# First pair of heads set up chunk by chunk in a one-core attention and expert kernel, with its own table of steps; weights' low parts on VectorE; ScalarE, GpSimd and SyncE unrolled

## The chip, the core and the metric

The kernel runs on one core of one Trainium2 chip. A time is the device time of one execution in microseconds (us); the kernel before takes 803.6 us, the median of three runs (803.44 to 805.21). PE is the tensor engine, DVE the vector engine, ACT the scalar engine, POOL GpSimd and SP the engine that issues most of the DMAs.

## What is computed

One layer over 2048 tokens of width 128 in fp32: causal attention with 16 heads of 64, keys and values through a latent of 128, then a residual and a layernorm, then 8 experts of which each token uses two, a residual and a layernorm.

```python
latent_kv = x @ w_kv_down
kv = latent_kv @ w_kv_up
k, v = (kv[..., :HD], kv[..., HD:])
q = (x @ w_q).reshape(Bx, Tx, N_HEAD, HEAD_SIZE)
att = jnp.einsum('bqhd,bkhd->bhqk', q, k) * HEAD_SIZE ** (-0.5)
att = jnp.where(causal, att, -jnp.inf)
att = jax.nn.softmax(att, axis=-1)
y = jnp.einsum('bhqk,bkhd->bqhd', att, v).reshape(Bx, Tx, HD) @ w_out
...
x = _layernorm(x + attention(x))
x = _layernorm(x + experts(x))
```

## The kernel before

**Numbers in two parts.** The kernel keeps an fp32 value as a high and a low fp16 part and makes a product of three matmuls (`mm3`, lines 490 to 492: high by high, high by low, low by high). Whatever PE leaves in a PSUM bank is therefore read twice: ACT copies the high part out (line 829), and behind it DVE computes what is left, the low part (line 954). The weights are treated in the same way: ACT writes the high part (line 781, whose function serves all weights), and for the big weights of all heads POOL writes the low part with two instructions each (lines 1301 and 1303), in three thirds of 128x1024 (q, k and v).

**Units and steps.** The 16 heads are 8 pairs. A head's scores are 36 units, in the order of its four chunks of 512 queries; a unit has 512 columns, but 256 where two narrow blocks at the diagonal stand alone, so its second unit has 256. The pairs make 576 units, and the program has a step for each. In step n PE issues the score of unit n+1 (lines 588, 590 and 591), a first group of work if the step has one, the product of unit n-1's probabilities with v (`pv_hi`, lines 605 and 609), a second group, the product for unit n-2 with the probabilities' low part (`pv_lo`, line 619), and what groups are left. ACT takes the exponential of each score (line 839) and POOL the low part of each probability tile (line 1310, `prob_lo`). The text numbers steps over the whole program: head 1 of the first pair begins with unit 36, the next pair with unit 72.

**Work.** The groups prepare what later scores need; they take turns in four PSUM banks, and PE waits at a bank until DVE (or the reader) has left it. A `qk` is one chunk of 512 tokens of the next pair's q or k (an `mm3`); eight chunks make `pair_qk`. A `v` is half of one head's v. A `max` is one tile of 128 queries by up to 512 keys of a score in high parts alone (line 542), from which DVE takes the row maximum (line 1003 at the diagonal, with the mask, line 1006 elsewhere, a reduction of a half's maxima in line 1024); a head has 40 of them, in ten groups of four, and every third group or so is a diagonal one. A `row` transposes a half's 8 maxima (line 548), DVE scales them (line 1016) and a DMA copies them as one further row into the operands of the scores. A `turn` transposes a chunk of a pair's output (line 553), behind DVE's reciprocal and normalisation (lines 1035 and 1042).

**Operands.** PE reads scores' and maxima's operands from `ops`, and every second maximum from a second copy of k, the twin (`oT` for the first head, `w1T` and `w2T` later). SP copies them there from `pair_qk` with three DMAs for the maxima (lines 417 to 419) and three for the scores (lines 424 to 426). SP is in order: for the next pair's head 0 it waits for the last k chunk and for the last score of head 0.

**What orders the work.** A table gives the steps of a pair, the same for each: groups of maxima from step 9 of a head on, every third step; rows at steps 20 and 40 of a head; the two halves of v at 6 and 7; q and k chunks at steps 13 to 34 of head 0, every third; turns at four steps of head 1:

```python
FIRST_MAX, APART = 9, 3
ROW_AT = (20, 40)
V_AT = (6, 7)
QK_AT = (13, 16, 19, 22, 25, 28, 31, 34)
TURNS = (13, 19, 31, 41)
```

The first pair has nobody to prepare it, so a set-up comes ahead of the steps: all four x chunks transposed, then q, latent and k of chunks 0 and 1, then of 2 and 3, two halves of v, and 24 maxima of head 0 with the first row. SP lays out both halves of `pair_qk`, each when its q and k chunks are complete, and the maxima read what it laid out. The other 16 maxima and the second row of head 0 stand in steps 0 to 5. After the set-up ACT splits the big weights' three thirds. PE and DVE are written out step by step over all pairs already; ACT, POOL and SP loop over seven pairs.

Of the kernel before, what the change touches and what calls it, by code (L numbers as in the profile page):

```python
# [16 lines left out]
F32 = mybir.dt.float32  # L17
# [6 lines left out]
P = 128  # L24
# [47 lines left out]
CONSTS = 9  # L72
WORK_BANKS = 4

# [14 lines left out]
LO_ON_POOL, _due = [], 0  # L89
for _i in [*range(NU), *range(NU)]:  # L90
    _due += tiles_of(_i) * (POOL_SHARE[_i >= FIRST_MAX])
    LO_ON_POOL.append(_due >= 50 * tiles_of(_i))
    if LO_ON_POOL[-1]:
        _due -= 100 * tiles_of(_i)


def lo_count(n):

    pairs, i = divmod(n, UB)
    mine = [on == LO_ON_POOL[i] for on in LO_ON_POOL]  # L100
    return LO_ON_POOL[i], pairs * sum(mine) + sum(mine[:i + 1])


def pair_work(last):

    steps = [[] for _ in range(UB + LEAD)]
    for phase in range(2):
        if last and phase:
            break
        at, head = phase * NU, 1 - phase  # L110
        steps[at + V_AT[0]].append(("v", head, 0))
        steps[at + V_AT[1]].append(("v", head, 1))
        for k, (t, g) in enumerate(MAXES):
            steps[at + FIRST_MAX + APART * (k // BATCH)].append(("max", head, t, g, k))
        for half in range(2):
            steps[at + ROW_AT[half]].append(("row", head, half))
    if last:
        for i in range(2 * BLOCKS // TPC):
            steps[NU + 3 + 4 * i].append(("experts", i))
        steps[NU + 33].append(("gate",))  # L120
    else:
        for i, n in enumerate(QK_AT):
            steps[n].append(("qk", "qk"[i // NCH], i % NCH))
    for c, n in enumerate(TURNS):
        steps[NU + n].insert(0, ("turn", c))
    return steps


SPLIT = ("x", "latent", "qk", "v", "turn", "experts", "gate")
# [7 lines left out]
def number(groups, after=()):  # L137

    before = [item for row in after for item in row]
    k, s = len(before), sum(item.work[0] in SPLIT for item in before)  # L140
    maxima = list(before[-1].maxima) if before else [0] * WORK_BANKS
    out = []
    for group in groups:
        row = []
        for w in group:
            if w[0] == "max":
                maxima[k % WORK_BANKS] = k // WORK_BANKS + 1
            row.append(Item(k, s, w, k % WORK_BANKS, k // WORK_BANKS, tuple(maxima)))
            k += 1
            s += w[0] in SPLIT  # L150
        out.append(row)
    return out


def groups(row):

    out = []
    for item in row:
        if item.work[0] == "max" and item.work[4] % BATCH:
            out[-1].append(item)  # L160
        else:
            out.append([item])
    return out
# [5 lines left out]
def is_first(w):  # L169

    return w[-1] == "first"


def place(steps, *work):

    return next(item for row in steps for item in row if item.work[:len(work)] == work)


_pair = pair_work(False)

EARLY = sum(t < NT // 2 for t, _ in MAXES)
BEFORE_ROW = BATCH
SET_UP = EARLY + BEFORE_ROW + 2 * BATCH
_first = [("max", 0, t, g, i, "first") for i, (t, g) in enumerate(MAXES)]
_half = [[[(kind, *what, g)] for kind, what in (("qk", "q"), ("latent", ""), ("qk", "k")) for g in (half, half + 1)]
         for half in range(0, NCH, 2)]
SETUP_STEPS = number([[("x", g)] for g in range(NCH)] + _half[0] + _half[1]
                     + [[("v", 0, 0)], [("v", 0, 1)]] + [[w] for w in _first[:EARLY + BEFORE_ROW] + [("row", 0, 0, "first")] + _first[EARLY + BEFORE_ROW:SET_UP]])
_lead = [_first[SET_UP + n * BATCH:SET_UP + (n + 1) * BATCH] for n in range(LEAD)]
_lead[(len(MAXES) - SET_UP) // BATCH + 1] = [("row", 0, 1, "first")]  # L190
LEAD_STEPS = number([_lead[n] + _pair[n] for n in range(LEAD)], SETUP_STEPS)
BODY_STEPS = number([_pair[n] + (_pair[n - UB] if n >= UB else []) for n in range(LEAD, UB + LEAD)],
                    SETUP_STEPS + LEAD_STEPS)
LAST_STEPS = number(pair_work(True)[LEAD:], SETUP_STEPS + LEAD_STEPS)
_body = [item for row in BODY_STEPS for item in row]
BODY_N = len(_body)
BODY_S = sum(item.work[0] in SPLIT for item in _body)
BODY_BANK = [sum(item.bank == b for item in _body) for b in range(WORK_BANKS)]

ALL_BANK = [(PAIRS - 1) * BODY_BANK[b] + sum(item.bank == b for row in SETUP_STEPS + LEAD_STEPS + LAST_STEPS for item in row)  # L200
            for b in range(WORK_BANKS)]
# [40 lines left out]
def closes(n, end=2 * UB):  # L242

    if not (0 <= n < end and opens(n + 1)):
        return None
    head, c, _, _ = unit(n)
    return head, c, head * NCH + c + n // UB * ACCS


def block_kernel(nc, x, w_kv_down, w_kv_up, w_q, w_out, W1, b1, W2, b2, Wg, bg, out):  # L250
    with ExitStack() as ctx:
# [7 lines left out]
        score_bank, work_bank, acc_bank = bank[0:2], bank[2:2 + WORK_BANKS], bank[2 + WORK_BANKS:8]  # L259
# [35 lines left out]

        fill = prob[:, 0, 0:2 * P].rearrange("p (v c) -> p v c", c=P)
# [50 lines left out]
        scaled_w = sem("scaled_w")  # L347
# [4 lines left out]
        work_free = [sem(f"work_free{b}") for b in range(WORK_BANKS)]  # L352
        for_max = [sem(f"for_max{h}") for h in range(2)]
        for_score = [sem(f"for_score{h}") for h in range(2)]
        for_max_early, for_score_early = sem("for_max_early"), sem("for_score_early")
# [4 lines left out]
        lo_dve, lo_pool = sem("lo_dve"), sem("lo_pool")  # L360
# [36 lines left out]

        block = ctx.enter_context(nc.Block())
# [3 lines left out]
        def _(sp):  # L402
            for g in range(NCH):
                sp.dma_start(x_sb[:, g * TPC:(g + 1) * TPC, :],
                             x[0, g * CH:(g + 1) * CH, :].rearrange("(t p) c -> p t c", p=P)).then_inc(in_x[g], DMA)
            sp.dma_start(raw_q, w_q).then_inc(in_w, DMA)
            sp.dma_start(raw_kv, w_kv_up).then_inc(in_w, DMA)
# [4 lines left out]
                .then_inc(in_small, DMA)  # L412

            def lay_out_for_max(h, max_sem, twin, cols=slice(0, T)):

                r = slice(h * HD, (h + 1) * HD)
                sp.dma_start(ops[h][0:HD, QA:KA + 1:2, cols], pair_qk[r, 0:3:2, cols]).then_inc(max_sem, DMA)
                sp.dma_start(ops[h][HD:P, QA, cols], pair_qk[r, 0, cols]).then_inc(max_sem, DMA)
                sp.dma_start(twin[HD:P, cols], pair_qk[r, 2, cols]).then_inc(max_sem, DMA)

            def lay_out_for_score(h, score_sem, cols=slice(0, T)):

                r = slice(h * HD, (h + 1) * HD)
                sp.dma_start(ops[h][HD:P, KA, cols], pair_qk[r, 3, cols]).then_inc(score_sem, DMA)
                sp.dma_start(ops[h][0:HD, QB, cols], pair_qk[r, 1, cols]).then_inc(score_sem, DMA)
                sp.dma_start(ops[h][0:HD, KBS, cols], pair_qk[r, 2, cols]).then_inc(score_sem, DMA)
# [14 lines left out]
            for half, steps in enumerate((SETUP_STEPS, LEAD_STEPS)):  # L441
# [3 lines left out]
                if half == 0:  # L445
                    lay_out_for_max(1, for_max[1], k_twin[1])
                    lay_out_for_score(1, for_score[1])
# [910 lines left out]
```

## Time and profile before

| what | value |
|---|---|
| median of three runs | 803.6 us (803.44 to 805.21) |
| the profiled execution | 803.56 us |
| its span, first to last instruction | 801.8 us |
| busy PE / DVE / ACT / POOL | 775.5 / 600.3 / 468.8 / 619.9 us |
| mean granted clock of PE | 0.979 |

Busy is the time in which an engine has an instruction under way; times of a view count from the span's start. The granted clock is a share of PE's full speed, 1.00 for 2.4 GHz and 0.50 for 1.2 GHz. An idle time is put down to the engine whose work ended it.

### The profile page before, as it was taken

The numbers are of one execution on the slowest core, as the hardware profiler recorded it, in microseconds if no ns is written. First come the engines' busy times: TensorE is split into PE (matmuls) and PEld (weight loads), VectorE is DVE, ScalarE is ACT, GpSimd is POOL, SyncE is SP. The second block draws the span as 40 slices with busy tenths as digits, with TensorE's granted clock in tenths as the row PEclk, the third lists the DMA queues.
The fourth block names the chain that finished last, engine by engine and source line by source line (L and its number), as shares of the span: only waits on it lengthen the run. The fifth ranks groups of instructions, "written<-read, shape, count | busy, mean of one in ns | idle before, by whom it ended". The sixth has DMA issues, their size and how long they took to land.

```text
span 801.8 us, 27816 instructions
## 1 busy us (share of the span) xinstructions
PE 775.5 (97%) x11373; PEld 508.6 (63%) x11373; DVE 600.3 (75%) x1556; ACT 468.8 (58%) x811; POOL 619.9 (77%) x632
## 2 busy tenths in 40 slices
PE   6899999999999999999999999999999999889996
PEld 2255666566656665666566656665666678767774
DVE  4878787878787868687868786878687733686887
ACT  4346666665666666656665666666656683234553
POOL 6778899889989898899799889988999993113443
PEclk9789999999999999999999999999999999989999
DMA  4620404040404040404041304120423300000000
GB/s 145 134 62 2 95 2 104 2 94 2 104 2 94 2 104 3 93 13 93 2 95 27 79 2 94 41 65 8 88 52 76 102 3 2 2 2 2 15 14 27
DMA packets 18796, 39.00 MB, mean 49 GB/s; under 512 B 2720, under 2 KB 10304, under 8 KB 18560
## 3 DMA queue, kind: packets, MB, share of 16 engines
q1 hardware_dynamic: 16624, 35.68, 20.1%
q8 instruction: 89, 1.46, 0.7%
q10 hardware_dynamic: 2064, 1.70, 0.7%
q14 instruction: 19, 0.16, 0.1%
HBM read 5.53 MB, written 1.05 MB: 8 GB/s over the span
## 4 chain that ended last, share of the span: by engine, by line
PE 74%; issue 12%; POOL 8%; DVE 2%; DMA 1%; POOLq 0%; ACT 0%; DVEq 0%; ACTq 0%
PE bank L591 14%; PE bank L588 14%; PE bank L542 10%; PE bank L605 10%; PE bank L609 8%; PE bank L619 8%; POOL prob_lo L1330 4%; POOL prob_lo L1310 4%; PE bank L490 2%; PE bank L491 2%; PE bank L492 2%; PE bank L590 2%; PE bank L553 2%; DVE part_max L1006 1%; DMA ops<-max_rows 1%
## 5 line engine op out<-in xcount | busy, mean ns | idle before, releaser
L1310 POOL TENSOR_TENSOR prob_lo<-prob 128x512 f16<-128x512 f32 (+1 forms) x576 | 556.2, 993 | 72.0 <-ACT prob L839 69.5
L839 ACT ACTIVATE prob<-bank 128x512 f32<-128x512 f32 (+1 forms) x576 | 328.8, 573 | 227.9 <-PE bank L591 216.8
L1006 DVE TENSOR_REDUCE part_max<-bank 128x1 f32<-128x512 f32 x384 | 238.2, 682 | 50.7 <-PE bank L542 49.0
L588 PE MATMUL bank<-ops 128*128 128x512 f16 (+3 forms) x640 | 222.7, 348 | 0.2 <-DMA ops<-max_rows 0.2
L591 PE MATMUL bank<-ops 96*128 96x512 f16 (+3 forms) x640 | 220.9, 350 | 0.0
L605 PEld LDWEIGHTS bank<-v_ext,prob 128*128 128x128 bf16 x2176 | 128.1, 98 | 114.7 <-issue 33.9
L605 PE MATMUL bank<-v_ext,prob 128*128 128x65 f16 x2176 | 162.1, 194 | 0.7 <-ACT prob L839 0.7
L619 PE MATMUL bank<-v_ext,prob_lo 128*128 128x65 f16 x2176 | 160.2, 194 | 1.0 <-POOL prob_lo L1310 0.9
L609 PE MATMUL bank<-v_ext,prob 128*128 128x64 f16 x2176 | 160.4, 193 | 0.0
L1003 DVE CUSTOM_DVE_ANT_0 bank<-bank,wide_max 128x128 f32<-128x128 f32 (+3 forms) x256 | 117.9, 522 | 14.1 <-PE bank L542 12.5
L619 PEld LDWEIGHTS bank<-v_ext,prob_lo 128*128 128x128 f16 x2176 | 105.0, 98 | 1.4 <-POOL prob_lo L1310 1.3
L609 PEld LDWEIGHTS bank<-v_ext,prob 128*128 128x128 bf16 x2176 | 105.4, 98 | 0.0
L1330 POOL TENSOR_TENSOR prob_lo<-prob 128x512 f16<-128x512 f32 x32 | 36.7, 1146 | 88.9 <-ACT prob L906 88.9
L542 PE MATMUL bank<-ops 64*128 64x512 f16 (+1 forms) x320 | 92.0, 359 | 1.7 <-DVE part_max L1006 0.8
L591 PEld LDWEIGHTS bank<-ops 96*128 96x128 f16 x640 | 62.2, 97 | 12.9 <-issue 0.4
L588 PEld LDWEIGHTS bank<-ops 128*128 128x128 f16 x640 | 62.9, 98 | 1.5 <-ACT prob L839 0.8
L906 ACT ACTIVATE prob<-bank,b1T 128x512 f32<-128x512 f32 x64 | 42.6, 687 | 35.4 <-PE bank L492 35.4
L542 PEld LDWEIGHTS bank<-ops 64*128 64x128 f16 x320 | 19.4, 94 | 63.2 <-issue 53.7
L590 PE MATMUL bank<-ident,wide_max 128*128 128x128 f16 x256 | 56.2, 219 | 0.0
L954 DVE SCALAR_TENSOR_TENSOR pair_qk<-bank,pair_qk 128x512 f16<-128x512 f32 x64 | 43.9, 687 | 9.9 <-ACT pair_qk L829 9.5
L490 PE MATMUL bank<-w2T,prob 128*128 128x128 f16 x256 | 45.6, 222 | 2.2 <-DVE ops L1200 1.7
L492 PE MATMUL bank<-w2T,prob_lo 128*128 128x128 f16 x256 | 45.6, 222 | 0.0
(165 smaller groups left out, 1179.8 us busy)
## 6 DMA issues: line engine op xcount, KB each, us to landing
ops<-pair_qk SPq DMA_DIRECT2D x62, 256.0 KB, 4.3
ops<-pair_qk SPq DMA_DIRECT2D x15, 512.0 KB, 4.6
w2T<-pair_qk SPq DMA_DIRECT2D x8, 256.0 KB, 5.7
w1T<-pair_qk SPq DMA_DIRECT2D x7, 256.0 KB, 5.8
w_cur<-w_all ACTq DMA_DIRECT2D x7, 192.0 KB, 4.7
x_sb<-in_L_attn_x_dram SPq DMA_DIRECT2D x4, 256.0 KB, 4.4
oT<-in_L_attn_w_kv_up_dram SPq DMA_DIRECT2D x1, 1024.0 KB, 8.4
ops<-pair_qk SPq DMA_DIRECT2D x8, 128.0 KB, 2.9
```

The lines of the kernel that those rows point to most:

```text
L542: last = nc.tensor.matmul(dst[:, 0:n], ops[h][r, QA, t * P:(t + 1) * P], keys[r, g * CH:g * CH + n], start=True, stop=True)
L588: nc.tensor.matmul(part, ops[h][:, KA, keys], ops[h][:, QA, qs], start=True, stop=False)
L590: nc.tensor.matmul(part[:, 0:P], mask_qk[:, CH - P:CH], ident16[:, :], start=False, stop=False)
L591: last = nc.tensor.matmul(part, ops[h][0:KB, KBS, keys], ops[h][0:KB, QB, qs], start=False, stop=True)
L605: nc.tensor.matmul(acc_of(c)[:, j, :], hi_of(prob[:, n % RING, cols]), v_ext[h][:, kb, 0:VW], start=fresh, stop=False, skip_group_check=True)
L609: nc.tensor.matmul(acc_of(c)[:, j, 0:HD], hi_of(prob[:, n % RING, cols]), v_ext[h][:, kb, VW:VX], start=False, stop=False, skip_group_chec ...
L619: last = nc.tensor.matmul(acc_of(c)[:, j, :], prob_lo[:, n % RING, at + (j - j0) * P:at + (j - j0 + 1) * P], v_ext[h][:, kb, 0:VW], start= ...
L839: nc.scalar.activation(prob[:, n % RING, 0:width], score_bank[n % 2][:, 0:width], ACT.Exp).then_inc(exps, 1)
L1003: ins = nc.vector.tensor_tensor_reduce(src[:, 0:n], src[:, 0:n], mask_qk[:, CH - n:CH], 1.0, NEG, ALU.add, ALU.max, accum_out=part_max[:, ...
L1006: ins = nc.vector.tensor_reduce(part_max[:, t, g:g + 1], src[:, 0:n], AX.X, ALU.max)
L1310: nc.gpsimd.tensor_tensor(prob_lo[:, n % RING, 0:width], src, hi_of(src), ALU.subtract).then_inc(lo_pool, 1)
L1330: nc.gpsimd.tensor_tensor(prob_lo[:, i % HID_RING, :], src, hi_of(src), ALU.subtract).then_inc(hid_lo_pool, 1)
```

## The change

The set-up goes chunk by chunk, and its projections may use the four banks of the scores and accumulators too (eight in all; `number` counts them). Its first 20 maxima read `pair_qk` itself, as do the even ones up to 38; SP copies only what else is read, chunk 0 and 1 first. For six of the eight q and k chunks ACT makes a second copy, in fp32 (line 829 of the changed kernel), and POOL computes the low part from it (line 1310); the two others keep DVE's. Head 0 has 16 maxima in the set-up and a row of 8 tiles; the other 24 go to steps 0, 2, 4, 6, 8 and 10, and the rows of tiles 8 to 11 and 12 to 15 to steps 5 and 14. Tables of their own place the first pair's maxima and rows, and the chunks of the second pair's q and k at steps 22 to 43. The big weights' raw values are asked for behind four small loads; ACT splits them within the set-up, and DVE writes the low parts in steps 1, 3 and 5. The engines ACT, POOL and SP are written out over all 576 units, and DVE sets to zero a part of the operands that POOL did.

```diff
-            sp.dma_start(raw_q, w_q).then_inc(in_w, DMA)
-            sp.dma_start(raw_kv, w_kv_up).then_inc(in_w, DMA)
             sp.dma_start(wg_raw, Wg).then_inc(in_small, DMA)
...
+            sp.dma_start(raw_q, w_q).then_inc(in_w, DMA)
+            sp.dma_start(raw_kv, w_kv_up).then_inc(in_w, DMA)
...
+SETUP_LO_ON_POOL = (("q", 1), ("k", 1), ("q", 2), ("k", 2), ("q", 3), ("k", 3))
+FIRST_DIRECT = 20
+FIRST_MAX_AT = (0, 2, 4, 6, 8, 10)
+FIRST_ROWS_AT = ((5, 8), (14, 12))
+MAX_AT = {0: (15, 17, 19, 21, 24, 27, 30, 33, 36, 39), 1: (13, 16, 18, 21, 24, 26, 29, 32, 34, 37)}
+MAX_ROW_AT = {0: (23, 42), 1: (22, 40)}
+FIRST_V_AT = (11, 12)
+SECOND_QK_AT = (22, 25, 28, 31, 34, 37, 40, 43)
...
+SETUP_ORDER = [[("x", 0)], [("x", 1)], [("latent", 0)], [("qk", 0, "q", 0)], [("qk", 0, "k", 0)], [("latent", 1)],
+               [max_of(0, 0, i) for i in range(4)], [("x", 2)], [("qk", 0, "q", 1)], [("qk", 0, "k", 1)],
+               [max_of(0, 0, i) for i in range(4, 8)], [("latent", 2)], [("x", 3)], [("qk", 0, "q", 2)],
+               [max_of(0, 0, i) for i in range(8, 12)], [("qk", 0, "k", 2)], [("latent", 3)], [("qk", 0, "q", 3)],
+               [("row", 0, 0, 0, NT // 2)], [("v", 0, 0, 0)], [max_of(0, 0, i) for i in range(12, 16)],
+               [("qk", 0, "k", 3)], [("v", 0, 0, 1)]]
...
+                    if p + h == 0 and (i < FIRST_DIRECT or i % 2 == 0):
+                        wait_hi(pe, "qk", 0, "q", t // TPC)
+                        wait_hi(pe, "qk", 0, "k", g)
+                        r, queries, keys = slice(0, HD), pair_qk[:, 0, :], pair_qk[:, 2, :]
...
+                if kind == "qk" and p == 0 and (which, g) in SETUP_LO_ON_POOL:
+                    nc.scalar.activation(first_scaled[:, SETUP_LO_ON_POOL.index((which, g)), :], src, ACT.Copy, scale=scale) \
+                        .then_inc(work_free[item.bank], 1)
...
+            wait_hi(sp, "qk", 0, "k", 1)
+            sp.dma_start(k_twin_first[HD:P, half[0]], pair_qk[rows, 2, half[0]]).then_inc(for_max[0], DMA)
...
+            sp.wait_ge(first_lo, 2)
+            sp.dma_start(ops[0][rows, QA:KA + 1, half[0]], pair_qk[rows, 0:3, half[0]]).then_inc(for_score_early, DMA)
+            sp.dma_start(ops[0][HD:P, QA:KA + 1:2, half[0]], pair_qk[rows, 0:4:3, half[0]]).then_inc(for_score_early, DMA)
+            sp.dma_start(ops[0][rows, KBS, half[0]], pair_qk[rows, 2, half[0]]).then_inc(for_score_early, DMA)
...
+            for p in range(PAIRS - 1):
+                wait_free(sp, "qk", p + 1, "k", NCH - 1)
+                sp.wait_ge(scores, p * UB + NU)
                 lay_out_for_max(0, for_max[0], k_twin[0])
...
+                if closes(n - LAG - 1):
+                    normalise(n - LAG - 1)
+                if n in (1, 3, 5):
+                    rest_of_weights(n // 2)
...
-                nc.gpsimd.tensor_scalar(src, src, WS, None, ALU.mult).then_inc(scaled_w, 1)
...
+            for i, (which, g) in enumerate(SETUP_LO_ON_POOL):
+                wait_free(pool, "qk", 0, which, g)
+                at, cols = 0 if which == "q" else 2, slice(g * CH, (g + 1) * CH)
+                nc.gpsimd.tensor_tensor(pair_qk[:, at + 1, cols], first_scaled[:, i, :], pair_qk[:, at, cols], ALU.subtract) \
+                    .then_inc(first_lo, 1)
```

What moves is shown at three places. In all of them `bank` is a PSUM bank, and line numbers of the changed kernel differ a little from those of the kernel before. From step 74 to the end PE's instructions stand in the same order in both.

The first place is ACT in the set-up; `oT` as a source holds the raw big weights and as a target the fp32 copies, and `prob` as a source the raw weights of pair 0. Before:

```order
L781 ACTIVATE wd<-prob 128x128
L781 ACTIVATE w_cur<-prob 128x3x128
L829 ACTIVATE xT<-bank 128x512 x4
L829 ACTIVATE pair_qk<-bank 128x512 x2
L829 ACTIVATE latT<-bank 128x512 x2
L829 ACTIVATE pair_qk<-bank 128x512 x4
L829 ACTIVATE latT<-bank 128x512 x2
L829 ACTIVATE pair_qk<-bank 128x512 x2
L829 ACTIVATE v_ext<-bank 128x8x64 x2
L781 ACTIVATE w_all<-oT 128x8x128 x3
```

And now, from the first latent chunk on, as far as the fourth x chunk:

```order
L827 ACTIVATE latT<-bank 128x512
L827 ACTIVATE pair_qk<-bank 128x512 x2
L827 ACTIVATE latT<-bank 128x512
L772 ACTIVATE w_all<-oT 128x8x128
L827 ACTIVATE xT<-bank 128x512
L827 ACTIVATE pair_qk<-bank 128x512
L829 ACTIVATE oT<-bank 128x512
L827 ACTIVATE pair_qk<-bank 128x512
L829 ACTIVATE oT<-bank 128x512
L827 ACTIVATE latT<-bank 128x512
L827 ACTIVATE xT<-bank 128x512
```

The first third of the big weights, `w_all`, stood last and now stands between the second latent chunk and the third x chunk, and each high part of a q or k chunk but the first two has an fp32 copy behind it.

The second place is DVE in the first steps, around steps 1 to 3; only the changed kernel has anything on `w_all` there:

```order
L1023 TENSOR_REDUCE wide_max<-part_max 128x4
L950 SCALAR_TENSOR_TENSOR w_all<-oT,w_all 128x8x128
L1007 TENSOR_REDUCE part_max<-bank 128x1 x4
L1029 RECIPROCAL recip<-bank 128x4
L1015 TENSOR_SCALAR max_rows<-bank 4x128
L1036 TENSOR_TENSOR heads_out<-bank,recip 128x4x64
L950 SCALAR_TENSOR_TENSOR w_all<-oT,w_all 128x8x128
L1007 TENSOR_REDUCE part_max<-bank 128x1 x8
```

These are the last two of the weights' three low parts, with a group of four full maxima between them and two such groups behind; the first of the three stands ahead of them.

The third place is DVE around the last chunk of the next pair's `pair_qk` and the first maxima that read it. Before:

```order
L954 SCALAR_TENSOR_TENSOR pair_qk<-bank,pair_qk 128x512
L1003 ISA bank,part_max<-bank,wide_max 128x128
...
L1024 TENSOR_REDUCE wide_max<-part_max 128x8
L1035 RECIPROCAL recip<-bank 128x4
L1042 TENSOR_TENSOR heads_out<-bank,recip 128x4x64
L1016 TENSOR_SCALAR max_rows<-bank 8x128
L1035 RECIPROCAL recip<-bank 128x4
L1042 TENSOR_TENSOR heads_out<-bank,recip 128x4x64
L954 SCALAR_TENSOR_TENSOR v_ext<-bank,v_ext 128x8x64 x2
L1003 ISA bank,part_max<-bank,wide_max 128x128
```

And now:

```order
L1023 TENSOR_REDUCE wide_max<-part_max 128x8
L1029 RECIPROCAL recip<-bank 128x4
L950 SCALAR_TENSOR_TENSOR pair_qk<-bank,pair_qk 128x512
L1036 TENSOR_TENSOR heads_out<-bank,recip 128x4x64
L1015 TENSOR_SCALAR max_rows<-bank 8x128
L950 SCALAR_TENSOR_TENSOR v_ext<-bank,v_ext 128x8x64 x2
L950 SCALAR_TENSOR_TENSOR pair_qk<-bank,pair_qk 128x512
L1029 RECIPROCAL recip<-bank 128x4
L1036 TENSOR_TENSOR heads_out<-bank,recip 128x4x64
L1004 ISA bank,part_max<-bank,wide_max 128x128
```

The last chunk stood ahead of the last diagonal group of head 1's maxima, the row and both halves of v; it now stands behind them, with a reciprocal and a normalisation between it and the next pair's first maximum.

## Rows read from the trace of the kernel before

**Rows 1.** The page's first line.

```profile
span 801.8 us, 27816 instructions
```

**Rows 2.** Busy by stretch: stretch, length, PE PEld DVE ACT POOL, clock, DMA share, GB/s.

```profile
116.00:193.00 77.00, 77.00 (x1201) 49.41 (x1199) 59.42 (x150) 49.35 (x87) 67.72 (x72) 1.00 0.25 52
```

**Rows 3.** PE in order of time: start, duration (us), engine, line, operation, count.

```profile
36.86 0.61 PE L588 MATMUL bank<-ops 128*128 128x512 f16 x1
...
63.44 0.27 PE L588 MATMUL bank<-ops 128*128 128x256 f16 x1
...
85.44 0.27 PE L588 MATMUL bank<-ops 128*128 128x256 f16 x1
...
122.81 0.27 PE L588 MATMUL bank<-ops 128*128 128x256 f16 x1
```

**Rows 4.** ACT in order of time, in the set-up.

```profile
17.54 1.89 ACT L829 ACTIVATE pair_qk<-bank 128x512 f16<-128x512 f32 x3 [0.21 <-PE bank L492]
...
24.34 2.93 ACT L781 ACTIVATE w_all<-oT 128x1024 f16<-128x1024 f32 x3
```

**Rows 5.** SP's queue in order of time, the raw weights' issue.

```profile
3.50 0.43 SPq L407 DMA_DIRECT2D oT<-in_L_attn_w_kv_up_dram  x1
```

**Rows 6.** DMA issues: count, KB each, median us from issue to landing.

```profile
oT<-in_L_attn_w_kv_up_dram SPq DMA_DIRECT2D x1, 1024.0 KB, 8.4
...
w1T<-pair_qk SPq DMA_DIRECT2D x7, 256.0 KB, 5.8
```

**Rows 7.** DVE in order of time, in the set-up.

```profile
23.78 1.39 DVE L954 SCALAR_TENSOR_TENSOR v_ext<-bank,v_ext 128x512 f16<-128x512 f32 x2
...
26.84 2.47 DVE L1006 TENSOR_REDUCE part_max<-bank 128x1 f32<-128x512 f32 x4
29.23 0.29 DVE L1003 CUSTOM_DVE_ANT_0 bank<-bank,wide_max 128x128 f32<-128x128 f32 x1
...
31.32 2.47 DVE L1006 TENSOR_REDUCE part_max<-bank 128x1 f32<-128x512 f32 x4
```

**Rows 8.** The tile of the output weights: ns min/median/max, first and last start.

```profile
L954 DVE SCALAR_TENSOR_TENSOR wo<-xT,wo x1: 1226/1226/1226, 635.7 to 635.7; 128x1024 f16<-128x1024 f32 x1
```

**Rows 9.** POOL by line, 636.3 to 637.7 us and 116 to 193 us.

```profile
L1310 POOL TENSOR_TENSOR prob_lo<-prob 128x512 f16<-128x512 f32 x1 | 1.6, 1592 | 0.4 <-ACT prob L839 0.4
...
L1310 POOL TENSOR_TENSOR prob_lo<-prob 128x512 f16<-128x512 f32 x64 | 65.0, 1039 | 9.3 <-ACT prob L839 9.0
```

**Rows 10.** PE in order of time, first matmuls of scores, in step order.

```profile
49.55 0.38 PE L588 MATMUL bank<-ops 128*128 128x512 f16 x1
51.11 0.27 PE L588 MATMUL bank<-ops 128*128 128x256 f16 x1
...
72.16 0.38 PE L588 MATMUL bank<-ops 128*128 128x512 f16 x1
73.61 0.38 PE L588 MATMUL bank<-ops 128*128 128x512 f16 x1
74.41 0.38 PE L588 MATMUL bank<-ops 128*128 128x512 f16 x1
75.85 0.38 PE L588 MATMUL bank<-ops 128*128 128x512 f16 x1
```

**Rows 11.** PE in order of time, end of the last k chunk.

```profile
84.13 0.38 PE L492 MATMUL bank<-latT,w_cur 128*128 128x512 f16 x1
```

**Rows 12.** SP's queue in order of time, behind that chunk.

```profile
87.32 2.14 SPq L419 DMA_DIRECT2D w1T<-pair_qk  x1
```

**Rows 13.** Busy time by stretch around the half clocks; columns as in rows 2.

```profile
7.75:11.16 3.41, 1.06 (x6) 0.64 (x7) 2.90 (x5) 1.49 (x3) 3.35 (x3) 1.00 0.85 344
11.16:14.58 3.42, 3.42 (x9) 1.22 (x8) 1.38 (x2) 1.35 (x3) 2.18 (x2) 0.50 0.01 1
24.80:28.20 3.40, 2.17 (x8) 0.58 (x7) 3.40 (x12) 2.47 (x3) 2.64 (x1) 1.00 0.83 190
...
28.20:45.20 17.00, 15.82 (x59) 4.80 (x60) 15.74 (x38) 2.11 (x4) 15.37 (x10) 0.50 0.59 125
```

More of the change, by code:

```diff
@@ L72 @@
 CONSTS = 9
+ROTATING = 4
 WORK_BANKS = 4
+SPLIT = ("x", "latent", "qk", "v", "turn", "experts", "gate")
 DMA = 16
@@ L86 @@
 TURNS = (13, 19, 31, 41)
[L89 to L108, printed above, removed]
-            break
[L110 to L120, printed above, removed]
-    else:
[L122 to L126, printed above, removed]
@@ L129 @@
-SPLIT = ("x", "latent", "qk", "v", "turn", "experts", "gate")
-Item = namedtuple("Item", "number split work bank turn maxima")
[L137 to L145, printed above, removed]
+EARLY = sum(t < NT // 2 for t, _ in MAXES)
+SET_UP = EARLY + BATCH
@@ new lines, in number @@
+def number(setup, steps):
+    k, s, others, turns, out = 0, 0, 0, [0] * (2 * ROTATING), []
+    rotate = 0
+    maxima = [0] * (2 * ROTATING)
+    for n, row in enumerate(setup + steps):
+        items = []
+        for w in row:
+            if n < len(setup) and w[0] in SPLIT and others >= ROTATING:
+                b = ROTATING + others % ROTATING
+                others += 1
+            elif n < len(setup) and w[0] in SPLIT:
+                b = others
+                others += 1
+            else:
+                b = rotate % ROTATING
+                rotate += 1
@@ L166, with row_dmas @@
 MID = next(i for i in range(NU) if UNITS[i][0] == NCH // 2)
[L169 to L201, printed above, removed]
+SETUP_ITEMS, STEP_ITEMS, ALL_BANK = number(SETUP_ORDER, STEPS)
+SETUP_BANK = [sum(item.bank == b for row in SETUP_ITEMS for item in row) for b in range(2 * ROTATING)]
+ROWS = [item.work for row in SETUP_ITEMS + STEP_ITEMS for item in row if item.work[0] == "row"]
+ITEMS = {item.work: item for row in SETUP_ITEMS + STEP_ITEMS for item in row}
+def row_dmas(p, h, last_tile=NT - 1):
+    return sum(w[2] == h and (w[1] < p or w[1] == p and w[3] <= last_tile) for w in ROWS)
 def defer(steps):
@@ L836, in exp @@
+                if kind == "v" and (h, half) == (1, 1) and p < PAIRS - 1:
+                    if p == 0:
+                        act.wait_ge(split_rest, 3)
+                    act.dma_start(w_cur[:, :, :], w_all[:, p + 1, :, :]).then_inc(w_loaded, DMA)
+            def exp(n):
                 width = unit(n)[3]
[L837 to L838 removed]
+                wait(act, pv_done, n - RING + 1)
+                act.wait_ge(scores, n + 1)
@@ new lines, in _ @@
+                    if item.work == ("qk", 0, "q", 2):
+                        split_all(1)
+            split_all(2)
+            for n, row in enumerate([[]] + STEP_ITEMS, -1):
+                for half, later in enumerate(ROW_COPY):
+                    for item in STEP_ITEMS[n - later] if n >= later else []:
+                        if item.work[0] == "row" and (item.work[3] > 0) == half:
+                            row_copy(item.work)
+                if n + 1 < ALL:
+                    exp(n + 1)
+                if n == ALL - NU + 1:
+                    act.wait_ge(wo_in, DMA)
+                    nc.scalar.activation(wo[:, 0, :], wo_raw.rearrange("p j c -> p (j c)"), ACT.Copy, scale=WS) \
+                        .then_inc(wo_hi, 1)
+                for item in row:
+                    if item.work[0] in SPLIT:
+                        do_work(item)
```

536 lines of the change are left out of this document (258 added, 278 removed).

## Prediction

> **What bounds the kernel now.** I read the page first [rows 1]: the span is 801.8 us, and the profiled execution took 803.56 us, which is the median of the runs (803.6); the sum below is made against 803.56. Then the busy times by stretch. In a stretch of two pairs PE is busy for 77.00 of 77.00 us at a granted clock of 1.00, while POOL has 67.72 and DVE 59.42 us [rows 2]: once the loop runs, PE alone sets the pace, and what another engine saves there is worth nothing. A difference can only come from the start, so the third view is PE in order of time. A step n of the program begins on PE with the score of unit n+1. The second unit of every head is 256 columns wide and so is unit 19, which marks three places [rows 3]: the first score stands at 36.86 us, step 18 begins at 63.44, step 36 (head 1) at 85.44, step 72 (next pair) at 122.81.
>
> From step 74 on the two kernels issue the same PE instructions in the same order. At the start of step 72 both have left the same maxima to do (the last four of the next pair's head 0). So the whole difference is how much earlier step 72 begins, if nothing afterwards is slower, and the plan is to lay out the changed kernel up to there by hand from durations of the old one.
>
> **Set-up.** After the change ACT is the engine with the most to do: x, latent, q, k and v are copied by it as before, and six of the eight q and k chunks are copied a second time, in f32, for POOL. One such copy takes 0.63 us, one third of the big weights 0.98 [rows 4]. The first big copy now stands early in ACT's order and needs the raw weights, which were issued at 3.50 us [rows 5] and landed after 8.4 [rows 6], so at 11.9; four small loads now go ahead of them in the same queue, and I take 12.3 (between 11.9 and 13.5, which is 1.6 us of later issue added). From there ACT has 18 copies (11.3 us) and two of the weights (2.0 us), which is 25.6 us without a wait; following each hand-off to PE and DVE in order I find 1.1 us of waits, so the last v copy ends at 26.7. DVE's low part of it takes 0.70 us [rows 7] and ends behind the four maxima ahead of it at 27.7. That matters because score 1 waits for this bank. Score 0 itself can go some 1.5 us before that. Against 36.86 this is about ten microseconds earlier, but with 16 maxima done where the old kernel had finished 20.
>
> **First steps.** From there DVE has no gap. A group of four full maxima costs 2.39 us, one of four diagonal ones with the reduction behind it 2.09, by the starts of the groups [rows 7]. The first step's maxima reach DVE at 28.4. Up to the maximum before the last group DVE does four full groups (9.6), one diagonal with reduction (2.1), the three weight parts, and reciprocal, row and normalisation (0.7). A weight part is 128x1024 from SBUF, as the output weights' low part is: 1226 ns [rows 8], so 3.7 in all. That makes 16.1 us and 44.5. PE is held by the four work banks all this time; it adds 0.7 for the last maximum and its remaining PV, so step 11 begins at 45.2. Now PE is ahead of nobody and sets the pace: a plain step is 0.80 us, one with a q or k chunk 1.45, one with four full maxima 1.44, one with half of v 1.56 [rows 10]. Steps 11 to 17 are seven plain ones (5.6), two halves of v (1.5), a row (0.1), a diagonal (0.5) and a full group (0.65): step 18 begins at 53.6, against 63.44. That is 9.8 us gained.
>
> What was POOL's weight work now stands on DVE, and here a rule speaks against the change. While the output weights' low part ran on DVE, at 635.7 us [rows 8], POOL's operation of that moment took 1592 ns, where one of this size takes 1039 in the pairs' stretch [rows 9]. The Trainium skill says in "SBUF — State Buffer", section "Who interferes with whom", that a DVE instruction with two SBUF inputs and a GpSimd one that reads SBUF take a common port pair by an exclusive lock and that the loser blocks fully; the row agrees. In the sum I use 1226 ns, which was measured beside a working POOL; the lower bound of a further wait is nothing, the upper one a whole POOL operation (1.04 us) for each of three, 3.1 us.
>
> **Steps 18 to 72.** Of 18 to 36 the old kernel made 22.0 us. The new order has one q or k chunk fewer in it (0.65) and a diagonal group for a full one (0.15): 21.2, so step 36 begins at 74.8. DVE's list for the same steps ends some two microseconds ahead of PE's, so PE stays the bound. Of 36 to 72 the old kernel made 37.4. Three chunks (1.95) and one full group (0.65) are moved in here: 40.0, and 114.8 without new waits.
>
> **A new wait.** There is one, at step 49. The last k chunk of the next pair moves from step 34 to 43, the first maxima that read it from 45 to 49, and between the two SP has to copy all of pair_qk's head into place. From the start of the chunk's last matmul to SP's third issue the old kernel took 3.19 us (84.13 to 87.32) [rows 11, 12], and that one lands 5.8 later [rows 6]: 9.0 us. PE has between the same two points only the rest of step 43 (0.3), five plain steps with narrow ones among them (4.1), and a score, a turn and a PV of step 49 (1.1, an estimate: a plain step and some for the turn): 5.5. So PE, which queues everything behind that matmul, stands 3.5 us. The old kernel had nine steps there and never waited. Bounds: 2.5, if the chunks are ready at once, and 4.5, if ACT's row copy is in front of the chunk's copy.
>
> A stand of that length has a second price. After the stretch in which PE was busy for only 1.06 of 3.41 us, the clock was granted at 0.50 for the next 3.42, and again after one with 2.17 of 3.40 at 24.80 [rows 13]. I take one such stretch, 3.4 us at half of 2.4 GHz: 1.7 us (between 0 and 3.4).
>
> The sum: 114.8 + 3.5 + 1.7 = 120.0 for step 72, against 122.81. That is 2.8 us earlier, and **800.8 us**. Unrolling ACT, POOL and SP I cost at nothing: PE was unrolled already and has no idle time at the old loops' edges [rows 2]; if that cover were gone, it would show in the pairs' period. The changed memsets lie before the first hand-off.
>
> **The rivals.** (1) No wait at step 49, because the copies land sooner than they did in [rows 6]: then 3.5 and 1.7 fall away, 795.6 us. For it speaks only that this is the one time that no row copy shares the DMA engines with them; the durations speak against it. (2) The clock falls early. Around 25.4 to 28.1 PE has little but score 0, as it had before the half clock at 28.20 [rows 13]. If it stays at half for some ten microseconds, PE and not DVE sets steps 1 to 5; I find the maxima then 1.5 us late: 802.3. (3) The port lock costs DVE its whole upper bound, 3.1 us: 803.9; with half of it 802.3. (4) Slower: the clock stays at half through steps 0 to 10, as it did before for 17 us from 28.2 on [rows 13]. PE's work there, eleven steps of 0.80 and six groups of 0.5 to 0.64, is 12.2 us at full clock and 24.4 at half, against the 17.0 that DVE needs (28.2 to 45.2): 7.4 us more, 808.2. It decides from the point where PE at half clock needs more than DVE, and where its small gaps keep the clock down; against it speaks that PE at half would then have no gaps, and that the old kernel's clock came back once scores ran densely. That the tables move nothing is excluded by the order.
>
> **How the numbers follow.** The forecast gets 0.40 (799.4 to 802.2 by the bounds of the wait and the clock), (1) 0.15, (2) 0.20, (3) 0.08, (4) 0.12, and 0.05 is left for what I don't see, more of it slow. About 0.2%, 1.6 us, is what a measurement of this kernel can tell from no change; so faster means under 802.0 and slower over 805.2. Faster takes most of the forecast, all of (1) and a little of (2): 0.52. Same takes the rest of the forecast, most of (2) and (3): 0.29. Slower takes (4) and what is unseen: 0.19. The range, 795.5 to 805.0, reaches over (1), (2) and (3) and leaves out (4) and a larger gain.
>
> **What would show it.** Right: score 0 near 26 us and score 1 near 28, DVE without gaps from there to 46, step 18 near 53.6 and step 36 near 74.8, then a gap of 3 to 4 us on PE ahead of the first maxima that read the twin of the next pair (ended by a DMA on pair_qk), a short stretch at half clock behind it, and pairs of the old period from step 72 on. Wrong, if step 18 is later than 56, if that gap is missing, or if the period of later pairs has changed.

## The result and the profile after

The changed kernel takes 808.07 us (median of seven runs, 806.57 to 809.88) against 803.68 for the kernel before (seven runs, 803.29 to 806.41): 1.0051 times as long, 95% interval 1.0038 to 1.0064. The forecast was 800.8 us and faster; it is slower. The profiled execution took 809.12 us.

The page's first line, then PE in order of time at the places of [rows 3] and at score 12, with which step 11 begins (start, duration, what; in brackets the idle time before and what ended it):

```profile
span 806.4 us, 27058 instructions
```

```profile
26.65 0.39 PE L596 MATMUL bank<-ops 128*128 128x512 f16 x1 [0.48 <-ACT oT L829]
...
28.16 0.28 PE L596 MATMUL bank<-ops 128*128 128x256 f16 x1 [0.85 <-DVE v_ext L950]
...
46.30 0.38 PE L596 MATMUL bank<-ops 128*128 128x512 f16 x1
...
54.60 0.27 PE L596 MATMUL bank<-ops 128*128 128x256 f16 x1
...
76.30 0.27 PE L596 MATMUL bank<-ops 128*128 128x256 f16 x1
...
126.80 0.27 PE L596 MATMUL bank<-ops 128*128 128x256 f16 x1
```

The first score stands 10.2 us earlier than in [rows 3], step 18 8.8 and step 36 9.1. Then all of it is given back and more: step 72 begins 4.0 us later, 126.80 against 122.81. From there to the end the changed kernel takes 679.6 us (806.4 less 126.80), the old one 679.0. The loss lies between 76 and 127 us.

SP's queue and PE around step 49. The last k chunk of the next pair ends on PE with the matmul at 86.58:

```profile
88.34 0.62 SPq L431 DMA_DIRECT2D ops<-pair_qk  x1
...
89.65 2.10 SPq L433 DMA_DIRECT2D w1T<-pair_qk  x1
```

```profile
86.58 0.38 PE L495 MATMUL bank<-latT,w_cur 128*128 128x512 f16 x1
...
90.86 0.38 PE L596 MATMUL bank<-ops 128*128 128x512 f16 x1
...
91.85 0.29 PE L619 MATMUL bank<-v_ext,prob 128*128 128x64 f16 x4
96.70 0.26 PE L548 MATMUL bank<-ops 64*128 64x128 f16 x1 [4.56 <-DMA w1T<-pair_qk]
...
97.95 0.50 PE L548 MATMUL bank<-w1T,ops 64*128 64x384 f16 x1 [0.57 <-DVE oT L950]
...
98.59 0.62 PE L596 MATMUL bank<-ops 128*128 128x512 f16 x1
...
100.11 0.62 PE L596 MATMUL bank<-ops 128*128 128x512 f16 x1
...
101.61 0.62 PE L596 MATMUL bank<-ops 128*128 128x512 f16 x1
...
104.21 0.41 PE L596 MATMUL bank<-ops 128*128 128x512 f16 x1
```

PE stands 4.56 us until the twin's copy has landed, 10.1 us behind the chunk, and 0.57 more for the fourth maximum: that one needs the bank of the turn in the same step, and DVE takes the turn's low part only behind the first maximum. From one score to the next (90.86 to 98.59) 7.73 us pass where 1.9 were planned (a plain step, the turn, a group). The three steps behind take 1.52, 1.50 and 2.60 us.

Busy time by stretch, columns as in [rows 2]:

```profile
87.22:90.63 3.41, 3.41 (x61) 2.38 (x59) 1.24 (x4) 2.76 (x5) 2.23 (x3) 1.00 0.30 60
90.63:94.05 3.42, 1.51 (x27) 1.18 (x23) 0.27 (x1) 1.68 (x3) 3.42 (x4) 1.00 1.00 202
94.05:97.46 3.41, 0.69 (x3) 0.14 (x3) 0.46 (x3) 0.00 (x0) 0.39 (x1) 0.50 0.97 208
97.46:100.87 3.41, 2.92 (x21) 1.56 (x22) 2.00 (x7) 0.60 (x1) 0.46 (x1) 0.50 0.35 72
100.87:104.29 3.42, 3.42 (x32) 1.68 (x31) 1.05 (x2) 1.19 (x2) 2.48 (x3) 0.50 0.00 0
104.29:107.70 3.41, 3.41 (x56) 2.49 (x54) 3.33 (x11) 1.45 (x3) 1.80 (x3) 1.00 0.02 5
```

The clock is granted at 0.50 (1.2 GHz) from 94.05 to 104.29, of which 5.7 us lie behind the step with the wait, with PE at work again: three stretches, not the one of the sum.

PE and DVE in step 68, right behind the turn of step 67:

```profile
120.00 0.60 PE L560 MATMUL bank<-ident,heads_out 128*128 128x128 f32 x4
...
120.81 0.38 PE L596 MATMUL bank<-ops 128*128 128x512 f16 x1
...
121.61 0.38 PE L548 MATMUL bank<-ops 64*128 64x512 f16 x1
123.16 0.39 PE L548 MATMUL bank<-w1T,ops 64*128 64x512 f16 x1 [1.17 <-DVE oT L950]
...
123.85 0.27 PE L596 MATMUL bank<-ops 128*128 128x256 f16 x1
```

```profile
121.81 0.69 DVE L1007 TENSOR_REDUCE part_max<-bank 128x1 f32<-128x512 f32 x1 [1.05 <-PE bank L548]
122.42 0.68 DVE L950 SCALAR_TENSOR_TENSOR oT<-bank,oT 128x512 f16<-128x512 f32 x1
```

DVE was idle for 1.05 us and then took the group's first maximum before the turn's low part, although it is this low part that frees the bank for which the fourth maximum waited. The step took 3.04 us, where one with a group takes 1.44 [rows 10]. In the old table no group stands in a turn's step or in the one behind it.

### The profile page after: what moved, and what is told of

Its sections match the earlier page's. It is cut to its first block, busy times and chain, and to the rows that moved or that the text cites. A ratio compares the mean times of both kernels' runs of the same rounds, so it can differ in the third digit from the quotient of the medians.

```text
span 806.4 us, 27058 instructions
## 1 busy us (share of the span) xinstructions
PE 774.9 (96%) x11374; PEld 510.0 (63%) x11374; DVE 602.3 (75%) x1557; ACT 471.1 (58%) x817; POOL 609.8 (76%) x630
## 3 DMA queue, kind: packets, MB, share of 16 engines
HBM read 5.53 MB, written 1.05 MB: 8 GB/s over the span
## 4 chain that ended last, share of the span: by engine, by line
PE 71%; issue 12%; POOL 8%; DVE 4%; DMA 3%; ACT 0%; SPq 0%; POOLq 0%; DVEq 0%; ACTq 0%
PE bank L599 13%; PE bank L596 13%; PE bank L548 10%; PE bank L615 9%; PE bank L628 7%; PE bank L619 7%; POOL prob_lo L1325 4%; POOL prob_lo L1317 4%; PE bank L493 3%; PE bank L494 3%; PE bank L495 3%; DVE part_max L1007 2%; PE bank L598 2%; PE bank L560 1%; DMA w1T<-pair_qk 1%
## 5 line engine op out<-in xcount | busy, mean ns | idle before, releaser
L548 PE MATMUL bank<-ops 64*128 64x128 f16 (+1 forms) x300 | 83.4, 352 | 4.6 <-DMA w1T<-pair_qk 4.6
L548 PEld LDWEIGHTS bank<-ops 64*128 64x128 f16 x300 | 17.7, 94 | 59.5 <-issue 55.7
L493 PE MATMUL bank<-w2T,prob 128*128 128x128 f16 x256 | 45.6, 222 | 2.4 <-DVE ops L1211 1.8
L494 PE MATMUL bank<-w2T,prob 128*128 128x128 f16 x256 | 45.6, 222 | 0.0
```

The lines of the kernel that those rows point to most:

```text
L493: nc.tensor.matmul(dst, stat_hi, mov_hi, start=start, stop=False)
L548: last = nc.tensor.matmul(dst[:, 0:n], queries[r, t * P:(t + 1) * P], keys[r, g * CH:g * CH + n], start=True, stop=True)
```

## The experiments

Each time stands beside the kernel before on the same chip; only ratios are compared. Since the first score of the same set-up comes anywhere from 25.5 to 28.2 us in these profiles, two stretches inside each profile are better measures than a position. Both are differences of starts like those shown above. Where an expectation places a wait at step 21, 22, 29, 39 or 62, it means the score of that number; the text here says score:

| run | ratio, 95% interval | score 1 to 12, us | score 12 to 73, us |
|---|---|---|---|
| changed kernel | 1.0051, 1.0038 to 1.0064 | 18.1 | 80.5 |
| changed kernel again | 1.0051, 1.0031 to 1.0071 | 17.9 | 79.7 |
| chunks four steps earlier | 1.0029, 1.0016 to 1.0042 | 18.2 | 77.8 |
| off the turn | 1.0014, 1.0001 to 1.0027 | 18.4 | 78.7 |
| wait filled | 1.0007, 0.9994 to 1.0020 | 18.4 | 78.0 |
| weights late | 0.9999, 0.9984 to 1.0014 | 16.2 | 80.4 |
| other tables | 0.9984, 0.9968 to 0.9999 | 17.9 | 75.2 |
| both | 0.9970, 0.9954 to 0.9986 | 15.2 | 76.3 |
| spread tables, weights late | 0.9916, 0.9899 to 0.9933 | 15.9 | 72.7 |
| spread tables, weights whole | 0.9941, 0.9924 to 0.9959 | 18.6 | 72.4 |
| three apart, weights late | 0.9914, 0.9893 to 0.9935 | 16.9 | 71.6 |

**Chunks earlier.**

```diff
-SECOND_QK_AT = (22, 25, 28, 31, 34, 37, 40, 43)
+SECOND_QK_AT = (18, 21, 24, 27, 30, 33, 36, 39)
```

> The changed kernel with the second pair's q and k chunks four steps earlier (18 to 39 in place of 22 to 43); nothing else. Theory A (the loss is the wait of the maxima in step 49 for the copies of pair_qk, with the half clock behind it): about 10 us passed from the last chunk's end to the landing; nine plain steps, two halves of v and a turn now lie between them, some 9.7 us, so PE's gap falls from 4.6 us to under 1, the half clock from 94 to 104 us is gone or a single short stretch, and the run takes 801 us (799.5 to 802.5). Theory B (the loss comes with the work added to DVE, the first steps and the engines written out, and the gap would only be filled by another): no change, 807 to 809 us.

Measured: 806.75 us. The wait fell to one of under 1 us (the fourth maximum's) and no half clock stood between 43 and 701 us: from score 50 to 54 PE took 6.0 us, in the changed kernel 13.3. But 4 us were lost ahead of it. Seven of the eight chunks now stood in the step of a group, and such a step and the next together mostly took 0.4 us more; and the score that needs the second row of maxima stood 1.54 us until the row's copy had landed, which was under way together with SP's earlier copies:

```profile
91.89 0.38 PE L596 MATMUL bank<-ops 128*128 128x512 f16 x1 [1.54 <-DMA ops<-max_rows]
```

So theory A is right about the wait and the clock; its time is missed by some 5 us (1.0029 where 801 us would have been 0.997), most of it what B had in mind: the gap was in part filled by others.

**Off the turn.**

```diff
-1: (13, 16, 18, 21, 24, 26, 29, 32, 34, 37)}
+1: (13, 16, 18, 21, 24, 26, 29, 33, 35, 37)}
```

> The changed kernel with two groups of the next pair's maxima one step later: steps 69 and 71 in place of 68 and 70, so that no group stands in the step right behind a turn. Theory A (DVE takes the turn's low part only behind that group's first maximum, and the group's fourth maximum needs the turn's bank): the step that took 3.05 us falls to about 1.5, so 1.5 us less than the changed kernel, 806.5 us; the gap in step 49 stays. Theory B (DVE is late there by its whole list): under 0.5 us, 808 us.

Measured: 805.68 us. The 3.04 us became 0.85 for that step and 1.29 for the next, which now has the group: 2.1 us for the two in place of 3.7. The groups moved back make later steps longer, and by score 75 0.8 us are left of it. So theory A is right about the step, and the trace shows less than its 1.5 us. The ratio fell by 0.0037, 3 us with some 1.5 of uncertainty; what the medians gained beyond the trace is not explained. The wait of step 49 was there as before.

**The wait filled.**

```diff
+                        if (p, h, i) == (1, 0, 0):
+                            for _ in range(18):
+                                nc.tensor.matmul(dst[:, :], wd[:, 0, :], xT[:, 0, 0:CH], start=True, stop=True)
                         if i == (0 if p + h else FIRST_DIRECT + 1):
```

> The changed kernel with 18 matmuls of 512 columns into the bank of the first maximum of the next pair, ahead of its wait for the copies; nothing reads what they write. The wait stays as long, but PE is busy through most of it. Theory A (the half clock from 94 to 104 us follows from the idle PE): granted clock 1.00 through that stretch, the three steps behind the wait 0.8, 0.8 and 1.45 us in place of 1.5, 1.5 and 2.6, so some 2.5 us less, 805.5 us. Theory B (the clock falls there for another reason): the half clock stays and the time is 808 us, or more if the 18 matmuls end later than the copies land.

Measured: 804.73 us. Busy by stretch, and PE at the end of the wait:

```profile
89.98:95.70 5.72, 5.16 (x38) 2.57 (x34) 0.04 (x1) 1.57 (x3) 3.57 (x4) 1.00 1.00 208
95.70:99.00 3.30, 2.51 (x37) 1.53 (x38) 2.47 (x9) 0.78 (x2) 0.30 (x1) 1.00 0.60 124
```

```profile
95.70 0.23 PE L551 MATMUL bank<-ops 64*128 64x128 f16 x1 [0.56 <-DMA w1T<-pair_qk]
```

The copies land as late as ever and the step still takes 7.35 us, but the clock stays at 1.00 and the three steps behind take 0.8, 0.8 and 1.45 in place of 1.52, 1.50 and 2.60: 2.6 us for work that computes nothing, 2.5 by score 73. The half clock follows from the idle PE.

**Only unrolled.**

```diff
-            with act.Fori(0, PAIRS - 1) as p:
+            for p in range(PAIRS - 1):
```

and the same for SP and POOL.

> The kernel before with the loops of ACT, POOL and SP over the pairs written out, nothing else. Theory A (unrolling is worth nothing either way, since PE was written out already and had no gap at the loops' edges): 803.6 us within 0.8. Theory B (longer programs on three engines cost time where they are fetched): slower by 1 us or more, spread over the pairs' starts.

Measured: 805.14 us, 1.0002 (0.9988 to 1.0015). Unrolling is worth nothing that can be measured.

**Weights late.** The edit's main lines; ACT's waits for the parts change with them.

```diff
-                if n in (1, 3, 5):
-                    rest_of_weights(n // 2)
+                if n in (1, 3, 5):
+                    rest_of_weights(n // 2, slice(1, 2))
+                if n in (45, 46, 47):
+                    rest_of_weights(n - 45, slice(2, PAIRS))
```

> The changed kernel with the big weights' low parts cut: in steps 1, 3 and 5 DVE makes only the second pair's (three of 128x128 in place of three of 128x1024), the other six pairs' in steps 45 to 47, where DVE stood idle for 3.7 us; the first pair's, which nobody reads, are left out. Theory A (DVE has no gap from score 1 to step 11, so its 4.4 us for the three parts are on the path): the first maxima behind them come some 3.6 us earlier, step 11 begins 2.5 to 3.5 us earlier until PE's own 12.2 us bind, and nothing of it is lost later: 805 us (804.3 to 805.9 by 808.1 for the changed kernel). Theory B (PE at half clock, or its waits for scores, hold these steps as well): under 1 us, 807 to 808 us.

Measured: 804.15 us. From score 1 to 12 it takes 16.2 us in place of 18.1: theory A, with less than its 2.5 to 3.5 us. The ratio fell by 0.0052, 4.2 us with some 1.6 of uncertainty, twice what this stretch shows; the rest is not explained. What the three parts cost in the changed kernel, DVE in order of time:

```profile
31.37 1.21 DVE L950 SCALAR_TENSOR_TENSOR w_all<-oT,w_all 128x1024 f16<-128x1024 f32 x1
...
34.57 1.99 DVE L950 SCALAR_TENSOR_TENSOR w_all<-oT,w_all 128x1024 f16<-128x1024 f32 x1
...
39.47 1.20 DVE L950 SCALAR_TENSOR_TENSOR w_all<-oT,w_all 128x1024 f16<-128x1024 f32 x1
```

The second took 0.78 more than the others. POOL was at work on five low parts of probabilities from 31.7 on and idle from 38.5 to 41.2, around the third:

```profile
31.72 6.73 POOL L1317 TENSOR_TENSOR prob_lo<-prob 128x512 f16<-128x512 f32 x5 [1.52 <-ACT prob L840]
```

The first and the fourth of those five by themselves:

```profile
31.72 1.76 POOL L1317 TENSOR_TENSOR prob_lo<-prob 128x512 f16<-128x512 f32 x1 [1.52 <-ACT prob L840]
...
35.44 2.02 POOL L1317 TENSOR_TENSOR prob_lo<-prob 128x512 f16<-128x512 f32 x1
```

The other three took 1.04 us, which is what one of this size takes in the pairs' stretch [rows 9]. These two began while DVE had a weight part under way, and ended 0.9 us behind it. DVE's second part began at 34.57, 0.13 us behind POOL's third, and is the only one of DVE's that came second. The Trainium skill's "SBUF — State Buffer", section "Who interferes with whom", has the two engines block each other over a shared port pair; the rows agree, with 0.8 us for DVE in one of three parts.

**Other tables, and both.**

```diff
-MAX_AT = {0: (15, 17, 19, 21, 24, 27, 30, 33, 36, 39), 1: (13, 16, 18, 21, 24, 26, 29, 32, 34, 37)}
-MAX_ROW_AT = {0: (23, 42), 1: (22, 40)}
+MAX_AT = {0: (15, 17, 19, 21, 24, 27, 30, 33, 36, 38), 1: (15, 17, 21, 23, 25, 27, 29, 33, 35, 37)}
+MAX_ROW_AT = {0: (23, 41), 1: (24, 40)}
...
-SECOND_QK_AT = (22, 25, 28, 31, 34, 37, 40, 43)
+SECOND_QK_AT = (18, 20, 22, 25, 28, 31, 34, 37)
```

> The changed kernel with other tables: the second pair's chunks at steps 18, 20, 22 and then each one step behind a group, up to 37; head 1's last group at 38 and its row at 41; the next pair's groups at 51, 53, 57, 59, 61, 63, 65, 69, 71, 73, none in a turn's step or right behind it. Theory A (the 10.5 us over plan between steps 36 and 72 are the wait of 4.6 with its second gap, the half clock behind it, and the groups behind turns): twelve steps with two halves of v, a row and a turn lie between the last chunk and the first maxima, more than the 10 us, so no gap, clock 1.00, and the time is 799 us (797.5 to 801). Theory B (what is moved earlier is paid earlier, as when all chunks stood four steps earlier in the groups' own steps, where each group and chunk cost 0.37 us more): 803 us or more, with the loss in steps 15 to 40.

> Both edits, the cut weights and the other tables. Theory A: the gains add, since one lies before step 11 and the other behind step 36: 796 us (794.5 to 798.5), faster than the kernel before by about 1%. Theory B: the earlier first steps are given back where DVE's list has less room, 799 us or more.

Measured: 802.00 us with the tables alone, 800.87 with both; both are faster than the kernel before, and both miss theory A's time, by 3 and 5 us. The wait of step 49 is gone and the clock stays at 1.00 from 32 us to 698 in the first. But three stretches with groups two steps apart lost some 1 to 2 us each (around scores 22, 39 and 62). The cut weights gained 2.7 us from score 1 to 12 on top of the tables, of which 1.1 went again at scores 49 to 51 (92.4 to 96.3 us), while or right after DVE makes the other pairs' parts (89.8 to 94.2).

**Spread tables.** The tables alone are shown; the cut weights are in it too.

```diff
+MAX_AT = {0: (13, 15, 18, 20, 23, 26, 28, 31, 34, 37), 1: (10, 12, 15, 18, 21, 24, 27, 30, 33, 36)}
+MAX_ROW_AT = {0: (22, 40), 1: (20, 40)}
+FIRST_V_AT = (10, 11)
+SECOND_QK_AT = (16, 19, 21, 24, 27, 29, 32, 35)
```

> The changed kernel with the cut weights (the other pairs' parts now in steps 40, 41 and 44) and tables that spread DVE's work: the first v at 10 and 11, head 1's groups at 13, 15, 18, 20, 23, 26, 28, 31, 34, 37 with a chunk of the second pair one step behind eight of them (16 to 35), rows at 22 and 40, and the next pair's groups at 46, 48, 51 and on every third step, which is nearly the old pattern. Theory A (what the run with both edits still lost, 0.9 us at step 22, 0.9 at step 39 and 1.4 around step 62, were groups too close for DVE): 797.3 us (796 to 799). Theory B (PE has to wait for DVE somewhere in any order, since DVE has as much to do in these steps as PE): 800 to 801 us, with the waits at other steps.

Measured: 796.33 us (795.47 to 798.33), against 803.34 for the kernel before: 0.9916 of it, theory A within its range, 7.0 us faster than the kernel before and, by the ratios, some 11 faster than the changed one. The page's first line and PE at score 73:

```profile
span 792.7 us, 27062 instructions
```

```profile
116.30 0.27 PE L596 MATMUL bank<-ops 128*128 128x256 f16 x1
```

Step 72 begins 6.5 us earlier than in [rows 3] and 10.5 earlier than in the changed kernel. Two waits for DVE of 1.2 us are left, each of which makes its interval some 1.5 us longer, at scores 21 and 29, where groups stand two steps apart with a chunk between.

**The wait in the old kernel.**

```diff
-QK_AT = (13, 16, 19, 22, 25, 28, 31, 34)
+QK_AT = (19, 22, 25, 28, 31, 34, 37, 40)
```

> The kernel before with every pair's chunks of q and k six steps later (19 to 40 in place of 13 to 34), nothing else: the wait of the changed kernel's second pair, put into all seven pairs of the old one. Between the last chunk and the first maxima lie five steps, two halves of v and a row, some 6.1 us, against 9 to 10 us to the landing. Theory A: PE stands 3 to 4 us ahead of the first maxima of every pair, with half clock behind it worth 1 to 3 us: 28 to 49 us in seven pairs, 832 to 853 us. Theory B (such a wait is mostly made up later in the pair, as PE has no work of its own that it delays): under 10 us, 804 to 814 us.

Measured: 842.66 us, 1.0486 (1.0456 to 1.0516), 39.3 us more. The waits of the whole run (who waited for what: us in total, times, longest):

```profile
PE bank L542 <- DMA w1T<-pair_qk: 27.2, 7, 4.7
```

Seven waits of 3.9 us on the mean, one in each of seven pairs. The other 12.1 us, 1.7 per pair, come on top of them; the clock fell to 0.50 behind six of the seven waits, and no run splits the 12.1 further. As the loss is larger than the waits, they are not made up later: theory A.

**Three apart, weights whole, and the changed kernel again.** The first against the run with spread tables; its rows and cut parts move by a step too. The second is that run with the whole parts of the changed kernel, the third has no edit.

```diff
-MAX_AT = {0: (13, 15, 18, 20, 23, 26, 28, 31, 34, 37), 1: (10, 12, 15, 18, 21, 24, 27, 30, 33, 36)}
+MAX_AT = {0: (12, 14, 17, 20, 23, 26, 29, 32, 35, 38), 1: (10, 12, 15, 18, 21, 24, 27, 30, 33, 36)}
-SECOND_QK_AT = (16, 19, 21, 24, 27, 29, 32, 35)
+SECOND_QK_AT = (15, 18, 21, 24, 27, 30, 33, 36)
```

> The run with spread tables, with head 1's groups three steps apart from step 14 on (12, 14, 17, 20 and so on to 38) and the second pair's chunks one step behind eight of them (15 to 36); row at 41, the cut weights' rest in steps 41, 42 and 44. Theory A (two groups two steps apart with a chunk between cost PE some 1 us of waiting for DVE, at steps 21 and 29 of the run before): both waits go, 2 us less against some 0.3 for the later last chunk, 794.6 us (793.5 to 796). Theory B (PE and DVE have equally much to do up to step 40, so the waits only move): 796 us, as the run with spread tables.

> The run with spread tables, with the weights' low parts as in the changed kernel: three whole ones on DVE in steps 1, 3 and 5, nothing in 40, 41 and 44. Theory A (DVE alone sets steps 1 to 10): 3.6 to 4.4 us of DVE more there, of which 2.5 to 3.5 are on the path and none is made up later: 799.3 us (798.6 to 800). Theory B (PE waits in these steps for other things too): under 1.2 us more, 796.3 to 797.5 us.

> The changed kernel as it is, a second time, beside the others of this call: how far its time differs between chips and calls. Both theories: 1.0051 of the kernel before within 0.002, 807.5 to 809 us, with the gap in step 49 and a half clock behind it again; the half clocks before step 20 may lie elsewhere.

Measured: 796.66 us with three steps between groups: both waits went and others came (PE waits 0.8 us for DVE at score 13 and 0.9 at score 41), so theory B. 799.72 with the weights whole: 0.0025 more than with the parts cut, 2.0 us with some 1.9 of uncertainty; from score 1 to 12 it takes 18.6 in place of 15.9 us, and by score 73 2.4 us are left of it. So the trace has theory A, and the ratios agree with it. The changed kernel again: 807.75 us, 1.0051, as the first time. The wait of step 49 is there again (7.69 us for the step), but the half clock lasts from 95.96 to 102.79, two stretches, and costs 1.3 us in the three steps behind, not 2.6.

## Why the prediction was wrong

- **What bounds it, and where the difference lies: held.** Both kernels need the same time from step 72 on, within 0.6 us, and the set-up is gained as forecast: score 0 at 26.65 (26 forecast), score 1 at 28.16 (28).
- **First steps: 1.1 us late.** From its first maxima on DVE had no gap, but these came 0.6 us late and one weight part took 0.78 more, which the sum had put at nothing (the rest went 0.3 faster): step 11 at 46.30 for 45.2. The 1226 ns of [rows 8] were a DVE instruction that began at 635.73 with POOL idle, and POOL's began behind it at 636.26; here DVE once came second. A part of rival (3), not the whole: 0.8 us of its 3.1.
- **From there to step 36: 0.4 us more.** Step 36 began at 76.30 for 74.8, with PE waiting for DVE where groups stand two steps apart.
- **The new wait: right place, too small.** 4.56 and 0.57 us and a slower end of the step, at half clock, make 5.8 over plan, for 3.5. PE's own work up to the wait was right (5.56 us for 5.5). The chunk's copies landed after 10.1 us for 9.0: the twin's took 6.9 from issue to landing, where the sum had the median, 5.8; the longest of the seven in the old profile is 6.7, and with it the sum gives 4.4. Three more copies were issued behind the twin's, which the old kernel held back until a row had been copied, but that they slowed it is not shown: with these held back as before, the later pairs' twin took 5.8 to 7.3 us in the changed kernel. The wait for the fourth maximum is in no term. The upper bound of 4.5 did not hold either. (The old table has ten steps between chunk and maxima, 35 to 44, not nine; the sum does not use it.)
- **The half clock: right cause, size by chance.** The sum took one stretch, 1.7 us; in this profile it stayed for three and cost 2.6 in the steps behind the wait, in the repeat for two and cost 1.3.
- **The step that failed outright is "114.8 without new waits".** It followed the last chunk's path to the first maxima and took the rest of the new table as free. A group right behind a turn (1.6 us) and groups two steps apart (0.5 at score 63) were waits too, and both can be read from the table and the durations of [rows 7] and [rows 10].

These are 1.5, 2.3, 0.9 and 2.1 us, 6.8 in all: step 72 at 126.8 for 120.0. With 0.6 behind step 72 and 1.0 more outside the span that is the way from the forecast to the profiled execution. Rival (4), the only slower one, forecast 808.2 and so came out at the right time for the wrong reason: two short half clocks stand in steps 0 to 11 (29.20 and 39.44, 3.41 us each), and DVE sets the pace there as the weights' runs show. They cost nothing that can be seen: in the run with the wait filled the clock is at 1.00 there throughout, and score 1 to 12 takes 18.4 us.

What stays open is why the same set-up reaches the first score 25.5 to 28.2 us after the start. The 0.6 us behind step 72 are no more than a difference between two executions: in the repeat the same stretch took 677.8 us, for 679.6.

## What to carry to other kernels

A start that is ten microseconds shorter is worth nothing while the table behind it is written for the old start: after each moved transfer, count the time from its producer to its first reader in steps, and compare it with the longest landing time that the profile shows, not with the median. A producer that shares banks with work in the next step needs its consumer first in line on the in-order engine. And a wait on the bounding engine can cost its clock too; 18 matmuls for nothing bought back 2.6 us here, but moving the chunk took away both this wait and the half clock.

## What was not expected

- The same copy of 256 KB on chip, the twin's, took 3.9 to 6.7 us from issue to landing in the seven pairs of the old kernel, and 5.8 to 7.3 in those of the changed one.
- A clock that had fallen in a wait of 4.6 us stayed at half for 5.7 us behind the step with the wait.
- A low part of 128x128 on DVE took 0.77, 0.45 and 0.27 us in the run with spread tables. The first two began inside a POOL instruction (30.91 against 30.49, 33.62 against 32.88) and ended 0.15 us behind it; at the third POOL was idle. So what a short instruction costs there depends on whether POOL has begun first.
